# The first groups of the second attention interleaved with the last steps of the linear attention, first statistics split, tail rows written by two queues

## The diff under test

Seven pieces of groups 0 and 1 of attention 2 on ACT (logs, normalise, turned, queries), three on DVE (two means, products of group 0) and six on PE are issued at the ends of the linear attention's steps 39 to 44. For that the eight PSUM banks of the attentions are named in another order, so that the early ones fall on banks that the linear attention has done with, and keys and values of group 0 wait for it. In the load phase DVE takes five groups of statistics, and the other three after the products of group 0; the means of groups 0 and 1 come one by one after their own statistics; 12 instead of 8 filling matmuls run ahead. In both attentions the table of ACT is loaded once, in the load phase; step 1 computes the keys ahead of the scores; the transposes of z wait for one sequence each; the eight tail writes go four on SP's queue and four on ACT's. The change in the linear attention's `sooner` arguments moves rectify of tile 1 to step 10's beginning and the scales of tile 0 to step 1's beginning.

```diff
-def straight(stages, count, buffers, sooner=()):
-    first = {stage for stage, _ in sooner}
+def straight(stages, count, buffers, sooner=(), between=()):
+    moved = [(stage, t) for stage, t, _ in sooner]
     for i in range(count + max(lag for _, lag in stages)):
...
         for stage, lag in stages:
-            if (1 if stage in first else 0) <= i - lag < count:
+            if 0 <= i - lag < count and (stage, i - lag) not in moved:
                 stage(i - lag, (i - lag) % buffers, (i - lag) // buffers)
+        for step, other in between:
+            if i == step:
+                other()
...
@@ load_phase
+        FIRST_GROUPS = 5
...
             act.dma_start(w["const"][:, 0:FIRST_WIDTH], dram["const"][:, 0:FIRST_WIDTH]).then_inc(sem["first"], 16)
+            act.preload_act_table_set("natural_log_exp_and_others")
             act.dma_start(w["early"][:, :], dram["early"]).then_inc(sem["early"], 16)
...
-            for j in range(NJ):
+            for j in range(FIRST_GROUPS):
+                group(dve, j)
+        def group(dve, j):
...
+        def rest(dve):
+            for j in range(FIRST_GROUPS, NJ):
+                group(dve, j)
             dve.wait_ge(*sem.at("const", 16))
             dve.wait_ge(*sem.at("wide", 16))
...
@@ attention_phase
     AT_STEP_1 = {ACT_ORDER[0]: [("normalise", 0), ("turned", 0), ("queries", 0)], DVE_ORDER[0]: [("products", 0)],
-                 PE_ORDER[0]: [("turn", 0), ("queries", 0), ("scores", 1), ("keys", 0)], POOL_ORDER[0]: []}
+                 PE_ORDER[0]: [("turn", 0), ("queries", 0), ("keys", 0), ("scores", 1)], POOL_ORDER[0]: []}
...
-        pN, pq, pk, pv, pS, pO, pW, pZ = [bank(f"bank{i}") for i in range(8)]
+        pq, pN, pW, pk, pZ, pv, pS, pO = [bank(f"bank{i}") for i in range(8)]
...
-        def run(stages, order):
-            for name, i in sequence(order):
-                stages[name](i, i % 2, i // 2)
+        def run(stages, order, part, engine):
+            for name, i in (sequence(order) if part is None else [part]):
+                if part is not None or (name, i) not in [(name, i) for _, name, i in fore[engine]]:
+                    stages[name](i, i % 2, i // 2)
...
-            sp.wait_ge(*sem.at("tail_rows", 1))
-            _, tails = nc.values_load_multi_w_load_instructions(
-                w["tail"][0:1, :], engines=[mybir.EngineType.SP], min_val=0, max_val=(E - 1) * REGION + N,
+            tails(sp, mybir.EngineType.SP, range(0, E // 2))
+        def tails(engine, name, experts):
+            engine.wait_ge(*sem.at("tail_rows", 1))
+            _, rows_of = nc.values_load_multi_w_load_instructions(
+                w["tail"][0:1, experts[0]:experts[-1] + 1], engines=[name], min_val=0, max_val=(E - 1) * REGION + N,
                 skip_runtime_bounds_check_because="a region starts at REGION * expert and holds at most N rows")
-            for e in range(E):
-                sp.dma_start(dram["sorted"][bass.ds(tails[e], P), :], dram["tails"][e * P:(e + 1) * P, :])\
-                  .then_inc(sem["tails"], 16)
+            for e, row in zip(experts, rows_of):
+                engine.dma_start(dram["sorted"][bass.ds(row, P), :], dram["tails"][e * P:(e + 1) * P, :])\
+                      .then_inc(sem["tails"], 16)
...
             def products(j, u, r):
...
+                for more in begun["rest"] if j == 0 else []:
+                    more(dve)
                 if j in (0, 2):
                     means(2 + j // 2)(dve)
...
-        def scalar(act):
-            act.preload_act_table_set("natural_log_exp_and_others")
-            for semaphore, count in begun["scalar"]:
+        def scalar(act, part=None):
+            for semaphore, count in begun["scalar"] if part is None else []:
                 act.wait_ge(semaphore, count)
...
             act.activation(total[:, :], pR[:, 0:E], ACT.Copy).then_inc(sem["all_sb"], 1)
+            tails(act, mybir.EngineType.Activation, range(E // 2, E))
...
             def turn_z(j, u, r):
-                pe.wait_ge(*sem.at("z", S * (j + 1)))
                 after(pe, sem, "zT_sb", j)
                 for s in range(S):
+                    pe.wait_ge(*sem.at("z", S * j + s + 1))
                     last = pe.transpose(pZ[:, s * P:(s + 1) * P], z_all[:, s, j, :], ident)
...
@@ linear_attention_phase
             straight([(aggregate2, 15), (invert, 12), (multiply(2), 11), (divide, 12), (total, 11), (statistics2, 14),
                       (numerator, 11), (statistics, 0), (carry, 11), (multiply(0), 10), (multiply(1), 10), (aggregate, 0),
-                      (scales, 1)], NT, 8)
+                      (scales, 1)], NT, 8, [(scales, 0, 1)], between["vector"](dve))
...
             straight([(logarithm, 1), (scale, 1), (outputs, 13), (denominator, 12), (turned, 6), (rectify, 9), (queries_keys, 7),
-                      (cosines, 7), (value, 7), (finish, 13), (normalise, 5), (turned_q, 9)], NT, 8, [(normalise, -1), (rectify, 8)])
+                      (cosines, 7), (value, 7), (finish, 13), (normalise, 5), (turned_q, 9)], NT, 8,
+                     [(normalise, 0, -1), (rectify, 0, 8), (rectify, 1, 10)], between["scalar"](act))
...
             straight([(combine, 13), (up_to[1], 10), (turn_q, 9), (cross, 11), (up_to[0], 10), (project, 6),
-                      (output, 12), (up_to[2], 10), (absorb, 10), (turn, 5)], NT, 8, [(up_to[1], 9), (up_to[0], 9), (up_to[2], 9), (absorb, 9)])
+                      (output, 12), (up_to[2], 10), (absorb, 10), (turn, 5)], NT, 8,
+                     [(up_to[1], 0, 9), (up_to[0], 0, 9), (up_to[2], 0, 9), (absorb, 0, 9)], between["tensor"](pe))
...
@@ macaron_kernel
-                lambda j: (of["moments"], S * (j + 1)), True, 8)
-            means_after.update({1: att1["means"](0), 4: att1["means"](1)})
+                lambda j: (of["moments"], S * (j + 1)), {engine: [] for engine in ["scalar", "vector", "tensor", "gpsimd"]}, 12)
+            means_after.update({0: att1["means"](0), 1: att1["means"](1)})
...
-                                   lambda j: (linear["sem"]["moments2"], NT - NJ + j + 1), False, 0)
+                                   lambda j: (linear["sem"]["moments2"], NT - NJ + j + 1), {
+                                       "scalar": [(39, "logs", 0), (40, "normalise", 0), (41, "turned", 0), (42, "queries", 0),
+                                                  (42, "normalise", 1), (43, "turned", 1), (44, "queries", 1)],
+                                       "vector": [(39, "means", 0), (41, "means", 1), (43, "products", 0)],
+                                       "tensor": [(40, "turn", 0), (41, "queries", 0), (41, "keys", 0), (42, "values", 0),
+                                                  (42, "turn", 1), (43, "queries", 1)], "gpsimd": []}, 0)
...
+            begun["keys"].append((linear["sem"]["state_sb"], NT - S))
+            begun["values"].append((linear["sem"]["prod0"], NT))
```

More of the change, by code:

```diff
@@ L75, in unrolled @@
                 stage(i - lag, (i - lag) % 8, (i - lag) // 8)
-def straight(stages, count, buffers, sooner=()):
-    first = {stage for stage, _ in sooner}
+def straight(stages, count, buffers, sooner=(), between=()):
+    moved = [(stage, t) for stage, t, _ in sooner]
     for i in range(count + max(lag for _, lag in stages)):
-        for stage, step in sooner:
+        for stage, t, step in sooner:
             if i == step:
-                stage(0, 0, 0)
+                stage(t, t % buffers, t // buffers)
         for stage, lag in stages:
-            if (1 if stage in first else 0) <= i - lag < count:
+            if 0 <= i - lag < count and (stage, i - lag) not in moved:
                 stage(i - lag, (i - lag) % buffers, (i - lag) // buffers)
+        for step, other in between:
+            if i == step:
+                other()
 def keep_busy(pe, bank, c, count):
@@ L215, in vector @@
                 dve.memset(w["values"][b][:, :], 1.0)
[L216 removed]
+            for j in range(FIRST_GROUPS):
+                group(dve, j)
+        def group(dve, j):
+            if True:
                 dve.wait_ge(*sem.at(f"x_loaded{j % 4}", 16 * (j // 4 + 1)))
@@ L238, in vector, with attention_phase @@
             dve.tensor_scalar(w["be2h"][:, :], w["be2"][:, :], 0.5, None, ALU.mult).then_inc(sem["be2h"], 1)
-        return {"sem": sem, "sync": sync, "gpsimd": nothing, "vector": vector, "scalar": scalar, "tensor": nothing}
-def attention_phase(nc, ctx, c, w, dram, tag, earlier, late, begun, group_ready, means_there, idle_before):
+        return {"sem": sem, "sync": sync, "gpsimd": nothing, "vector": vector, "scalar": scalar, "tensor": nothing,
+                "rest": rest}
+def attention_phase(nc, ctx, c, w, dram, tag, earlier, late, begun, group_ready, fore, idle_before):
     SB = S * P
@@ L387, in gpsimd, with vector @@
             run({"with_bias": with_bias, "second": second, "scatter0": scatter(0), "scatter1": scatter(1),
[L388 to L398, removed]
```

(59 more changed lines are left out.)

## What the kernel has to compute

```python
def _L0_ffn_ref(x, ...):
    y = _layer_norm(x + _mha(x, Wqkv, bqkv, Wo, bo), g1, be1)    # softmax over the S = 4 sequences
    z = _layer_norm(y + _moe(y, Wg, W1, b1, W2, b2), g2, be2)    # expert = argmax of 8 logits
    return z
def _L0_attn_ref(x, wq, wk, wv, wo):
    q, k, v = x @ wq, x @ wk, x @ wv                             # 16 heads of 8, rotary on q and k
    Q, K = relu(q), relu(k)
    kv_cumsum, k_cumsum = cumsum(K (x) v, axis=1), cumsum(K, axis=1)
    out = einsum(Q, kv_cumsum) / (einsum(Q, k_cumsum) + EPS)
    return out @ wo
x = x + 0.5 * _L0_ffn_ref(_layernorm(x), ...)
x = x + _L0_attn_ref(_layernorm(x), ...)
x = x + 0.5 * _L0_ffn_ref(_layernorm(x), ...)
```

## Where the time went without the edit

| | us |
|---|---|
| time, median of 3 runs | 583.54 (580.82 to 586.25) |
| profiled execution: its own time, its span | 583.21, 581.4 |
| busy PE, DVE, ACT, POOL | 474.8, 443.1, 364.4, 301.3 |
| last linear-attention DVE instruction | ends 369.81 |
| last instructions of attention 2 on PE | 472.4 |
| first transpose of experts 2 | 484.50 |

### Profiler output for the unedited kernel

One profiled execution on the slowest core, in us unless ns is written; L12 is line 12 of the kernel. 1 busy time (PEld: TensorE's weight loads), 2 busy tenths in 40 slices (PEclk: granted clock), 3 DMA queues, 4 the chain that ended last, 5 costly groups with the idle time before them and its releaser, 6 DMA issues.

```text
span 581.4 us, 13991 instructions
## 1 busy us (share of the span) xinstructions
PE 474.8 (82%) x3568; PEld 376.3 (65%) x3568; DVE 443.1 (76%) x1467; ACT 364.4 (63%) x1140; POOL 301.3 (52%) x306
## 2 busy tenths in 40 slices
PE   4699886389699947899999999479987639979994
PEld 3377664289699944565656665237766429969994
DVE  5789996338497854799999999359999533858786
ACT  3457756258598835777776774436774525858883
POOL 1232765604244445999898896113375560424444
PEclk9989999599999986999999999669999758998998
DMA  9800112453232123000000000000011245323311
GB/s 277 344 2 3 65 51 82 143 168 98 66 93 84 34 70 108 2 2 2 2 1 2 2 1 2 1 0 2 11 65 48 76 152 168 91 65 88 84 33 38
DMA packets 27037, 38.17 MB, mean 66 GB/s; under 512 B 4192, under 2 KB 22624, under 8 KB 26432
## 3 DMA queue, kind: packets, MB, share of 16 engines
q1 hardware_dynamic: 20816, 22.64, 13.3%
q0 software_dynamic: 5568, 13.64, 6.7%
q10 hardware_dynamic: 576, 0.99, 0.7%
HBM read 23.63 MB, written 16.69 MB: 69 GB/s over the span
## 4 chain that ended last, share of the span: by engine, by line
PE 30%; DVE 12%; issue 9%; ACT 5%; ACTq 1%; POOL 1%; DVEq 1%; DMA 0%; POOLq 0%
PE e_h L889 4%; PE e_o L900 4%; PE la_bank_sumB L1266 3%; PE la_bank_sumA L1266 2%; DVE a_prod L406 2%; PE la_bank_qkv L1275 2%; PE la_bank_sumC L1266 2%; DVE la_prod L1065 2%; PE la_bank_cross L1302 2%; PE e_o L95 1%; PE la_bank_out L1313 1%; ACT a_n L589 1%; PE a_bank L681 1%; DVE a_weighted L452 1%; PE la_bank_out L1314 1%
## 5 line engine op out<-in xcount | busy, mean ns | idle before, releaser
L382 POOL DMA_INDIRECT rows_sorted<-w_rows,a_where x64 | 62.2, 972 | 55.2 <-DVE a_where L532 40.8
L889 PE MATMUL e_h<-e_yT,e_w 128*128 128x128 f32 x624 | 83.8, 278 | 5.2 <-DVE e_hb L916 5.2
L900 PE MATMUL e_o<-w_w,e_hT 128*128 x624 | 83.4, 277 | 0.0
L889 PEld LDWEIGHTS e_h<-e_yT,e_w 128*128 128x128 f32 x624 | 76.4, 193 | 6.0 <-issue 6.0
L900 PEld LDWEIGHTS e_o<-w_w,e_hT 128*128 128x128 f32 x624 | 76.6, 193 | 0.0
L1150 POOL TENSOR_TENSOR la_kv<-la_relu,w_values 128x1152 f32<-128x1152 f32 x32 | 69.5, 2174 | 7.5 <-ACT la_relu L1219 7.5
L916 DVE TENSOR_TENSOR e_hb<-e_h,w_late 128x512 f32<-128x512 f32 x78 | 53.9, 691 | 22.4 <-PE e_h L889 22.2
L830 POOL DMA_INDIRECT out<-e_out,e_rows x39 | 37.3, 957 | 63.0 <-DVE e_out L952 59.7
L830 POOL DMA_INDIRECT rows_x<-e_out,e_rows x39 | 37.4, 960 | 61.2 <-DVE e_out L952 60.3
L366 POOL TENSOR_TENSOR w_rows<-a_n,w_wide 128x512 f32<-128x512 f32 x16 | 20.4, 1277 | 71.0 <-ACT a_n L589 70.8
L846 ACT ACTIVATE e_w<-w_w 128x512 f32 x78 | 48.0, 616 | 13.1 <-issue 11.9
(11 more groups left out here) (155 smaller groups left out, 1221.8 us busy)
## 6 DMA issues: line engine op xcount, KB each, us to landing
e_rows<-rows_sorted SPq DMA_DIRECT2D x78, 130.0 KB, 2.2
w_w<-in_w SPq DMA_DIRECT2D x2, 2048.0 KB, 12.4
rows_sorted<-in_tails SPq DMA_DIRECT2D x16, 130.0 KB, 3.2
w_rows<-in_x SPq DMA_DIRECT2D x8, 256.0 KB, 5.4
w_rows<-rows_x SPq DMA_DIRECT2D x7, 256.0 KB, 4.8
rows_sorted<-w_rows,a_where POOLq DMA_INDIRECT x64
rows_sorted<-in_tails SPq DMA_DIRECT2D x1, 910.0 KB, 5.8
rows_x<-e_out,e_rows POOLq DMA_INDIRECT x39
```

Source lines behind the costliest of these rows:

```text
L382: pool.indirect_dma_start(dram["sorted"], bass.IndirectOffsetOnAxis(ap=where[:, j * S + s:j * S + s + 1], axis=0), rows[:, s, j, :], None) ...
L889: last = pe.matmul(pH[u % 2][:, k * P:(k + 1) * P], w1[u % 2][:, k * P:(k + 1) * P], yT[u % 4][:, :], start=True, stop=True)
L900: last = pe.matmul(pO[u % 2][:, 0:D], hT[u % 2][:, k * P:(k + 1) * P], w["w2"][:, bass.ds(e * DF + k * D, D)], start=False, stop=(k == NC ...
```

## On the chip

Faster: a run takes 3.3% less time than it did.

| | before | after |
|---|---|---|
| time, median (4 runs each) | 584.89 us | 565.08 us (563.20 to 567.83) |
| ratio, 95% interval | | 0.9671 (0.9598 to 0.9743) |
| profiled execution: own time, span | 583.21, 581.4 us | 567.83, 566.0 us |

The kernel became 3.3% faster. The two profiled executions differ by 15.4 us, less than the medians (19.8 us): the four executions of the kernel before spread by 6.7 us and those of the kernel after by 4.6. So a stage is read from traces, and the size of the whole from the ratio of the medians. "Products j" are the products of queries and keys of group j on DVE.

The account below looks back on a forecast made before the run. The prediction took pipeline-filling latency, with no engine full, to bound the kernel where the change acts. Interleaving 13.5, start 2, tails 2 and z 0.5 sum to 18 us: 565.5 from 583.5 us, 8 chances in 10 for 559 to 572.

Parts of the forecast that it names:

- Idle time, not work, was removed: Start of attention 2: no engine is full, time is pipeline-filling latency; DVE idles 4.39 and 5.32 us before products 0 and 1.
- Where the products land: Attention 2: products of group 0 at about 369 us, of group 1 at about 373.5 instead of 387.10.
- The cost to the linear attention: End of the linear attention: ACT's four normalisations and PE's added blocks stand ahead of its work, delaying it 1 to 2 us.
- What gives the 13.5 us: Attention 2: group 0's inputs made during steps 39 to 42 bring products 1 13.5 us sooner, table load's 1.28 us included.
- The sum: Whole kernel: 13.5 + 2 + 2 + 0.5 = 18 us, so 565.5 us from 583.5.
- The start: Start of attention 1: normalise 0 and products 0 wait for less; products 1 perhaps 2 us earlier than 23.64.
- The tails: Experts' first loads waited 2.8 us for tails in two waits; two queues give 2 us, scatters binding soon after.
- The transposes of z: Attentions: earlier transposes of z may give 0.5 us.
- The clock as the main cause: Rival in the experiments, attention 2: the interleaving gains by holding TensorE's clock up; filling without interleaving gives about 566 us.

## Review

### Why the prediction was right in the total and wrong in two steps

**The main cause.** The kernel became 3.3% faster (ratio 0.9671, 19 us; forecast 18) because attention 2 now gets going at the end of the linear attention. The products (queries with keys, on DVE) of its group 1 began 22.9 us after the start of the last large reduction before, and 9.4 us after it now: 13.6 us. Two parts of the change make this up: the interleaving of attention 2's first pieces with the linear attention's last steps; and the single table load together with the new order (keys ahead of scores, banks). Taking the interleaving out and leaving the rest gave 575.0 us against 565.1 (ratios 0.9859 and 0.9671, about 11 us). Adding it to a kernel that has only the single table load, the bank order and keys ahead of scores (and two moved steps in the linear attention, which took 146.1 us with them and 145.7 without) took the ratio from 0.9858 to 0.9744, 6.7 us. The traces give 7.8 us at the products (17.1 or 17.2 to 9.4) in both pairs, less what it costs the linear attention. So the interleaving is worth 7 to 11 us, and the table load and the order some 8 us (ratio 0.9858).

**Idle time, not work, was removed: right.** The prediction read the stretch as the latency of a chain with DVE idle. DVE's busy time over the whole kernel was 443.1 us before and 441.7 after. DVE's idle time ahead of the products of attention 2's groups 0 and 1 had been 4.39 and 5.32 us; now the row of group 0 shows none and that of group 1 0.57.

**Where the products land: right.** Group 0 was put at about 369 us and group 1 at 373.5; they came at 367.5 and 372.5, behind a last reduction that itself came 1.06 us sooner. (The forecast shift, 387.10 to 373.5, is 13.6 us; it was written as 13.5.)

**The cost to the linear attention: right in kind, at the low end.** The prediction charged 1 to 2 us for inserted pieces standing ahead of its own work. From the first normalised tile to the last reduction it took 147.1 to 147.4 us with the pieces and 146.1 to 146.6 without (145.7 in the kernel before): about 1 us. Behind that, one of its reciprocals waited 1.89 us for ACT, which was normalising group 1.

**What gives the 13.5 us: wrong.** The prediction counted them to the interleaving, with 1.3 us for the table load. The step that failed is the one from "products 1 come 13.5 us sooner" to "the interleaving does it". In the kernel without the interleaving, with the start, the tails and the z waits put back, the group 0 products stood 13.1 us behind the last reduction instead of 14.6, and those of group 1 4.1 us behind group 0's instead of 8.4: 5.8 us with no interleaving. Of the 4.3 us between the products, 1.94 is the block of group 0's scores that had stood ahead of group 1's keys. The diff named this order; the prediction had no term for it. The rest is TensorE's clock: transpose, queries and keys of group 1 took 1.11, 2.07 and 2.08 us before and 0.66, 1.13 and 1.05 us there. The granted clock was 0.50 from 376 to 382 us before, and 0.89 there: the 1.2 GHz level, and mostly the 2.4 GHz one. The new order did not bring the clock, as transpose and queries stand ahead of the scores in both. What differed ahead of them is PE's idle time in front of attention 2's first transpose, 4.10 us in the kernel before and 2.69 us there, with the table load gone; whether that made the difference was not tried. The table load took 1.28 us in the trace before, and the distance to the products of group 0 shrank by 1.5 us with it gone. The Trainium skill puts the load itself at about 1.28 us in "ScalarE: Activation LUTs" (What ACT_TABLE_LOAD costs), and the trace agrees.

**The sum: right partly by luck.** Of the start's 2 us nothing carried, and the tails gave 1.1 of their 2 us in the traces of before and after. What made up for them had no term: attention 1, too, has the single table load and the keys ahead of the scores. Its total came 3.1 us sooner (105.86 against 108.97 us), and 1.3 and 2.8 us sooner in the two kernels that have there only the table load and the order.

**The start: wrong, the gain of 2 us did not carry.** The products of attention 1's group 1 came 3.6 us sooner than before. With the start alone put back (all eight statistics ahead of the first products, 8 filling matmuls), the kernel took 567.45 us against 565.08, ratios 0.9695 and 0.9671: within the noise. In the traces of the two, products 1 were 2.3 us apart (22.36 and 20.08 us) and products 2 were level (31.59 and 31.58). The earlier start left PE waiting 3.24 us before the scores of group 1, while DVE worked off the postponed statistics. In the six microseconds behind that the granted clock was 0.62, and a block of queries took 1.91 us instead of 1.02. The four kernels with the earlier start all had a granted clock of 0.61 to 0.78 there and products 2 at 30.7 to 31.9 us; the three with the old start and the new order had 1.00 and 30.9 to 31.6. At the end of attention 1 nothing of the shift was left (its total was copied at 105.86 us, against 105.72 with the start put back). So the prediction's step, that a shift of group 1's products carries to the end, did not hold where the clock fell behind it.

**The tails: 2 us forecast, 1.1 to 1.6 us measured.** From the copy of the totals to the first transpose of the experts it took 11.9 us in attention 1 and 12.1 in attention 2 before, and 11.6 and 11.3 us after: 1.1 us together. The two kernels with all eight tail writes back on SyncE's queue had 12.2 to 12.7, the five with two queues 11.4 to 11.6 in attention 1 and 11.3 to 12.2 in attention 2, so the means differ by 1.6 us over both attentions. The wait for tails that SyncE's queue shows was not the prize: it rose from 2.8 to 6.9 us while the stretch became shorter. In attention 2 GpSimd now issues scatters until 2.3 us after SyncE's last tail is issued, and SyncE's queue waits another 0.6 us for scatters behind the tails, which it did not before. So the scatters bind now, as the prediction said; how much faster scatters would give was not tried.

**The transposes of z: 0.5 us forecast.** From products 1 to the total of attention 2 the three kernels with one wait per sequence and no interleaving took 82.9, 83.1 and 83.0 us, the two with the old wait 84.3 and 84.5. That is 1.4 us, but the changed kernel itself had 84.0, and the one with the start put back 85.5, its group 2 products being 2.5 us later than elsewhere. The new waits were not taken back alone, so their size stays open.

**The clock as the main cause: not so.** With the interleaving out, 12 filling matmuls at the start of attention 2 brought the queries and keys of group 0 to 1.13 and 1.02 us from 2.07 and 1.77. They ran for 5.10 us, though, and held back the first transpose by 2.0 us; the kernel took 576.1 us against 575.0 without them. Six filling matmuls ran 2.77 us, held nothing back and left the queries at 2.07 us: 574.5 us. Neither comes near 565. With the interleaving out and no filling, only transpose, queries and keys of group 0 ran slowly, 2.2 us above their fast times; the interleaving moved the products by 7.8. The Trainium skill says in "TensorE: Matmul & The Clock Gate" (What's actually happening) that the throttled state is the default and activity releases it. The traces agree: behind PE's wait of 3.24 us in attention 1 the granted clock was 0.62, and behind 5.10 us of filling it was 1.00 for 3 us. Filling was no gain here, since the first groups wait for a chain over three engines.

**What stays open.** The sizes of the parts do not add up exactly: the interleaving is 6.7 us by one pair and 11 by the other, and the earlier start, the tails and the z waits together gave 4.3 us with the interleaving (0.9744 to 0.9671) and nothing without it (0.9858 and 0.9859). The intervals of the ratios, 0.004 to 0.007 either way, cover both. The table load, the bank order and the keys ahead of the scores were only taken together, so their shares of the 8 us are read from one trace each.

### What to carry to other kernels

Where one phase ends in crumbs and the next begins with a chain across engines, put the first pieces of the next one into the last steps of the old one on every engine. Count what the inserted pieces hold up in order: here 1 us against 7 to 11. Before giving a gain to the large part of a change, price each reordering in its diff by the block that it moves off the chain: a block of scores ahead of the keys was 1.9 us. Look at the granted clock there too: half clock on three blocks was another 2.4. An early shift is worth only what is left of it further on (here nothing of 2.3 us): compare the same milestone two groups later, not the first one.

### What was not expected of the hardware

The granted clock depended on how the same instructions happened to fall. Between products 0 and 1 of attention 2, queries and keys of group 1 took 1.13 and 1.05 us in one kernel without interleaving, and 1.56 and 1.92 us in the one with 12 filling matmuls, whose PE had run 5.10 us of filling before; its products 1 came 6.1 us behind products 0 instead of 4.1. Filling of 2.77 us changed nothing. Filling of 5.10 us raised the clock for the next four blocks (transpose, queries and keys of group 0, transpose of group 1), and the queries of group 1 were slow again.
